# Turning the attention outputs by identity products before the output projection

**Profiler page.** The page is one execution under the profiler, slowest core; times in us unless marked ns, Lnnn a source line. Parts: engine busy times, 40 slices in busy tenths (PEclk is TensorE's granted clock), DMA queues, the critical chain, the costliest instruction groups (busy, mean ns, idle before and its releaser), DMA issues.

```text
span 141.8 us, 2513 instructions; the slowest of 8 cores (137.4 to 141.8 us)
## 1 busy us (share of the span) xinstructions
PE 101.7 (72%) x902; PEld 95.7 (67%) x902; DVE 99.7 (70%) x229; ACT 30.4 (21%) x91; POOL 68.4 (48%) x125
## 2 busy tenths in 40 slices
PE   7867967042000059989899669999983999999992
PEld 7855956021000059979798559999873999989981
DVE  0013671799999999999999799989999211175252
ACT  3001343320011021521420325252300001052200
POOL 3000240998769988799459992442893000100000
PEclk9999999755555555999999995699997579999999
DMA  4992519473799899100000000014000000100001
GB/s 87 197 285 96 104 12 224 72 194 71 194 268 282 271 357 365 49 0 0 0 5 0 0 2 0 0 35 158 0 0 0 5 0 0 42 0 5 0 0 37
DMA packets 10679, 12.11 MB, mean 85 GB/s; under 512 B 6956, under 2 KB 9132, under 8 KB 10284
## 3 DMA queue, kind: packets, MB, share of 16 engines
q1 hardware_dynamic: 9548, 10.58, 26.6%
q10 hardware_dynamic: 1120, 1.39, 3.6%
HBM read 10.70 MB, written 1.27 MB: 84 GB/s over the span
## 4 chain that ended last, share of the span: by engine, by line
DVE 46%; PE 29%; issue 14%; DMA 5%; ACT 2%; POOL 2%; SPq 1%; DVEq 0%; ACTq 0%; POOLq 0%
PE bank L445 25%; DVE S L1278 8%; DVE prod L1256 7%; DVE W L1262 6%; DMA patch_room<-w_patch 5%; DVE o_last L1226 5%; DVE terms L1271 4%; PE bank L626 3%; DVE dve_room L344 2%; DVE X L351 2%; DVE o_lane L1233 1%; DVE x L1122 1%; DVE newt L1160 1%; PE bank L685 1%; SPq L371 1%
## 5 line engine op out<-in xcount | busy, mean ns | idle before, releaser
L1025 POOL TENSOR_TENSOR read<-S,qdec 128x256 f32<-128x256 f32 x32 | 23.1, 732 | 12.8 <-DVE terms L1271 8.8
L445 PE MATMUL bank<-read,cst 128*128 128x128 f32 (+1 forms) x120 | 16.9, 310 | 17.0 <-POOL read L1033 17.0
L445 PEld LDWEIGHTS bank<-read,cst 128*128 128x128 f32 x120 | 16.5, 225 | 17.5 <-issue 16.6
L925 POOL TENSOR_TENSOR rstd<-vare,minus_half 72x2 f32<-72x2 f32 (+1 forms) x4 | 2.5, 632 | 28.5 <-DVE vare L1117 28.5
L675 PE MATMUL bank<-mean_w 128*128 128x128 f32 x94 | 13.4, 305 | 1.1 <-DVE mean_w L1090 1.1
L1256 DVE TENSOR_TENSOR prod<-S,X 128x512 f32<-128x512 f32 x16 | 13.5, 846 | 0.4
L675 PEld LDWEIGHTS bank<-mean_w 128*128 128x128 f32 x94 | 12.7, 218 | 1.1 <-DVE mean_w L1090 1.1
L445 PE MATMUL bank<-x,wu 128*128 128x144 f32 (+1 forms) x80 | 13.3, 331 | 0.3 <-DVE patch_room L1396 0.3
L445 PEld LDWEIGHTS bank<-x,wu 128*128 128x128 f32 x80 | 12.9, 235 | 0.6 <-DVE patch_room L1396 0.5
L1271 DVE TENSOR_TENSOR terms<-W,kend 128x512 f32<-128x512 f32 x16 | 13.0, 810 | 0.2
L1278 DVE TENSOR_REDUCE S<-terms 128x128 f32<-128x640 f32 x16 | 13.0, 811 | 0.1
(11 more groups left out here) (124 smaller groups left out, 186.1 us busy)
## 6 DMA issues: line engine op xcount, KB each, us to landing
wu<-w_up SPq DMA_DIRECT2D x1, 2048.0 KB, 14.9
wd<-w_down SPq DMA_DIRECT2D x1, 2048.0 KB, 20.8
wo<-w_out SPq DMA_DIRECT2D x1, 1024.0 KB, 8.5
wq_room<-comb_d SPq DMA_DIRECT2D x1, 648.0 KB, 4.5
patch_room<-w_patch ACTq DMA_DIRECT2D x2, 256.0 KB, 5.2
wsu<-w_shared_up SPq DMA_DIRECT2D x1, 512.0 KB, 15.4
patch_room<-patches SPq DMA_DIRECT2D x3, 144.0 KB, 5.6
kin<-k_d SPq DMA_DIRECT2D x1, 384.0 KB, 4.4
```

Of the source, the lines that this page charges most:

```text
L445: mm = pe.matmul(dst, l, r, start=(n == 0), stop=(n == len(pairs) - 1))
L1025: pool.tensor_tensor(read[:, c, dims], S[:, g, :, dims].rearrange("p r j -> p j r").unsqueeze(3) .to_broadcast([P, half, ROWS, C]), qdec[i ...
```

**Old kernel.**

| | before |
|---|---|
| time, median of 3 runs | 142.79 us (142.48 to 143.31) |
| the profiled execution's own time | 143.64 us |
| its span on the slowest core (core 0) | 141.8 us |
| spans of the 8 cores | 137.4 to 141.8 us |
| busy on core 0: PE, DVE, POOL, ACT | 101.7, 99.7, 68.4, 30.4 us |
| chain that ended last: DVE, PE, issue | 46%, 29%, 14% |

**Reference program.**

```python
def step(S, inp):
    q_t, k_t, v_t, a_t, b_t = inp
    Sk = jnp.einsum('bhij,bhj->bhi', S, k_t)
    a = a_t[..., None, None]
    b = b_t[..., None, None]
    S = a * (S - b * Sk[..., :, None] * k_t[..., None, :]) + b * v_t[..., :, None] * k_t[..., None, :]
    o = jnp.einsum('bhij,bhj->bhi', S, q_t)
    return (S, o)
_, outs = jax.lax.scan(step, S0, (qT, kT, vT, aT, bT))
out = jnp.moveaxis(outs, 0, 1).reshape(B, T, D)
return out @ Wout.T
...
h = _L0_tok_ref(x, L0_tok_W, L0_tok_b, L0_tok_pos_embd)
h = jnp.concatenate([h, txt], axis=1)
h = h + _L0_attn_ref(_layernorm(h, axis=-1), L0_attn_Wqkv, L0_attn_Wg, L0_attn_bg, L0_attn_Wb, L0_attn_bb, L0_attn_Wout)
h = h + _L0_ffn_ref(_layernorm(h, axis=-1), L0_ffn_router_w, ...)
```

**Modification.** The outputs are written to `o_lane` once, without masks. `heads_turned` multiplies slices of the identity matrix (the 32 columns of one batch's lanes) with `o_lane`, sixteen products for each tile (4 batches x 4 groups of rows), each into its own quarter of the partitions of bank 4. That makes 128 full rows of (row group, head, half), for 2 turns; ScalarE copies them to `o_heads`. `attention_out` then takes 2 passes for each block, 8 in all for both tiles, and `wo` has no copies and a quarter of the size. The places of some fillers move: ScalarE's and GpSimd's plans, the residual and norm of tile 0 by one or two gaps of the recurrence, and six instead of five down projections ahead of the turn of tile 1, with a seventh between the turn and the projection. The last chunk's readout waits for its state only.

```diff
-FIRST_DOWN = (4, 5, 0, 6, 1, 7, 2, 3, E)
-DOWN_BEFORE = 5
+FIRST_DOWN = (4, 5, 0, 6, 1, 2, 3, 7, E)
+DOWN_BEFORE = 6
...
-WARM_SUMS, WARM_OUT, WARM_NORM = 14, 14, 5
+WARM_SUMS, WARM_OUT, WARM_TURN, WARM_NORM = 14, 14, 3, 5
...
-PREPARE_PLAN = (1, 3, 3, 2, 2, 2, 1, 1, 0)
-
-ACT_PLAN = (0, 1, 0, 3, 5, 2, 1, 1)
-POOL_PLAN = (4, 3, 1, 0, 0, 1, 0, 0)
+PREPARE_PLAN = (1, 3, 3, 2, 2, 2, 1, 1, 2)
+
+ACT_PLAN = (1, 1, 1, 3, 4, 2, 1, 1)
+POOL_PLAN = (2, 3, 1, 0, 0, 1, 0, 0)
...
-        wo = sb("wo", [P, ROWS, D])
+        wo = sb("wo", [P, TURNS, D])
...
-        o_last = sb("o_last", [P, 2, ROWS, C])
-        o_lane = per_tile("o_lane", lambda i: [P, ROWS, B, STEPS[i]])
+        o_lane = per_tile("o_lane", lambda i: [P, ROWS, STEPS[i]])
+        o_heads = per_tile("o_heads", lambda i: [P, TURNS, TOK[i]])
...
-                if n or i:
+                if n:
                     pe.wait_ge(act_sums, SUM0[i] + n)
+                elif i:
+                    pe.wait_ge(act_turned, i)
...
+            def heads_turned(i):
+
+                pe.wait_ge(act_sums, SUM0[i] + len(SUMS[i]))
+                pe.wait_ge(dve_o, OLAST0[i] + CHUNKS[i] - SUM_END[i])
+                by_turn = bank[4][:, 0:TURNS * TOK[i]].rearrange("p (q b t) -> p q b t", q=TURNS, b=B)
+                rows = o_lane[i][:].rearrange("p (q r) t -> p q r t", r=QUADS)
+                for b in range(B):
+                    for r in range(QUADS):
+                        mm = pe.matmul(by_turn[r * QUAD:(r + 1) * QUAD, :, b], ident[:, b * QUAD:(b + 1) * QUAD],
+                                       rows[:, :, r], start=True, stop=True)
+                mm.then_inc(pe_turned, 1)
+
             def attention_out(i):
 
                 t = TOK[i]
-                pe.wait_ge(act_sums, SUM0[i] + len(SUMS[i]))
-                pe.wait_ge(dve_olane, OLAST0[i] + CHUNKS[i] - SUM_END[i])
+                pe.wait_ge(act_turned, i + 1)
                 if i == 0:
                     pe.wait_ge(ld_out, 16)
                 for blk in range(KD):
                     matmuls(bank[7][:, blk * t:(blk + 1) * t],
-                            [(wo[:, r, blk * P:(blk + 1) * P], o_lane[i][:, r].rearrange("p b t -> p (b t)"))
-                             for r in range(ROWS)], pe_wout if blk == KD - 1 else None)
+                            [(wo[:, n, blk * P:(blk + 1) * P], o_heads[i][:, n]) for n in range(TURNS)],
+                            pe_wout if blk == KD - 1 else None)
...
-                        pe.wait_ge(act_sums, SUM0[1] + len(SUMS[1]))
...
             warm(WARM_OUT)
+            heads_turned(0)
+            warm(WARM_TURN)
             attention_out(0)
...
             for n in range(DOWN_BEFORE):
                 down(n)
+            heads_turned(1)
+            down(DOWN_BEFORE)
             attention_out(1)
-            for n in range(DOWN_BEFORE, E):
+            for n in range(DOWN_BEFORE + 1, E):
                 down(n)
...
-                for batch in range(B):
-                    ins = act.activation(
-                        o_lane[i][:, :, batch, a * C:b * C].rearrange("p r (n c) -> p n r c", c=C),
-                        bank[4][:, 0:(b - a) * ROWS * C].rearrange("p (n r c) -> p n r c", r=ROWS, c=C), ACT.Copy,
-                        scale=batch_of[:, batch:batch + 1])
-                ins.then_inc(act_sums, 1)
+                act.activation(o_lane[i][:, :, a * C:b * C].rearrange("p r (n c) -> p n r c", c=C),
+                               bank[4][:, 0:(b - a) * ROWS * C].rearrange("p (n r c) -> p n r c", r=ROWS, c=C),
+                               ACT.Copy).then_inc(act_sums, 1)
+
+            def heads_turned(i):
+                act.wait_ge(pe_turned, i + 1)
+                act.activation(o_heads[i][:], bank[4][:, 0:TURNS * TOK[i]].rearrange("p (q t) -> p q t", q=TURNS),
+                               ACT.Copy).then_inc(act_turned, 1)
...
-            todo = [lambda: squares(1, 0), lambda: deviations(0), lambda: hidden(0), lambda: hidden(1),
+            todo = [lambda: heads_turned(0), lambda: squares(1, 0), lambda: deviations(0), lambda: hidden(0), lambda: hidden(1),
...
+            heads_turned(1)
             squares(1, 1)
...
-                    pool.wait_ge(dve_prod, g)
+                    if g < sum(CHUNKS) - 1:
+                        pool.wait_ge(dve_prod, g)
+                    else:
+                        pool.wait_ge(dve_S, g + 1)
...
             def outputs(i, c):
-                g = CHUNK0[i] + c
-                n = OLAST0[i] + c - SUM_END[i]
-                dve.wait_ge(pool_read, READS * (g + 1))
-                dve.tensor_reduce(o_last[:, n % 2], read[:, c].rearrange("p x r c -> p r c x"), AX.X, ALU.add).then_inc(dve_o, 1)
-
-            def lanes(i, c):
-
-                n = OLAST0[i] + c - SUM_END[i]
-                shape = [P, ROWS, B, C]
-                dve.wait_ge(dve_o, n + 1)
-                dve.tensor_tensor(o_lane[i][:, :, :, c * C:(c + 1) * C],
-                                  o_last[:, n % 2].unsqueeze(2).to_broadcast(shape),
-                                  batch_of.unsqueeze(1).unsqueeze(3).to_broadcast(shape), ALU.mult)\
-                   .then_inc(dve_olane, 1)
+                dve.wait_ge(pool_read, READS * (CHUNK0[i] + c + 1))
+                dve.tensor_reduce(o_lane[i][:, :, c * C:(c + 1) * C], read[:, c].rearrange("p x r c -> p r c x"), AX.X,
+                                  ALU.add).then_inc(dve_o, 1)
...
-            spread([lambda: outputs(0, 7), lambda: lanes(0, 7), lambda: outputs(0, 8),
-                    lambda: lanes(0, 8)],
-                   [(0, 8, 1), (0, 8, 3), (1, 0, 0), (1, 0, 0)])
+            spread([lambda: outputs(0, 7), lambda: outputs(0, 8)], [(0, 8, 1), (1, 0, 0)])
...
-            spread(parts, [(1, 1, 3), (1, 2, 0), (1, 2, 3), (1, 3, 0), (1, 3, 1), (1, 3, 2)]
-                   + ([(1, 3, 3)] * 3 + [(1, 3, 4)] * 4 + sorted(free(1, 4) * 3))[:len(parts) - 6])
+            spread(parts, [(1, 1, 2), (1, 1, 4), (1, 2, 1), (1, 2, 4), (1, 3, 0), (1, 3, 1)]
+                   + ([(1, 3, 2)] * 3 + [(1, 3, 3)] * 4 + sorted(free(1, 4) * 3))[:len(parts) - 6])
...
-                spread([lambda c=c: outputs(1, c), lambda c=c: lanes(1, c)], [(1, at, gap), (1, at, gap + 1)])
+                gaps[1][at][gap].append(lambda c=c: outputs(1, c))
...
-    w_lanes = np.broadcast_to(a(L0_attn_Wout).T.reshape(H, HALVES, ROWS, D)[None],
-                              (B, H, HALVES, ROWS, D)).reshape(P, ROWS, D)
+    w_turned = a(L0_attn_Wout).T.reshape(H, HALVES, TURNS, QUADS, D).transpose(3, 0, 1, 2, 4).reshape(P, TURNS, D)
```

More of the change, by code:

```diff
@@ L46 @@
 QUAD = H * HALVES
+QUADS = P // QUAD
+TURNS = ROWS // QUADS
 CHUNKS = tuple(s // C for s in STEPS)
@@ L72 @@
 C_GATE = C_IOTA + E
-C_BATCH = C_GATE + 2
-CONSTS = C_BATCH + B
+CONSTS = C_GATE + 2
 PIECES = 3
@@ L165, in fused_block @@
         heads_of = cst[:, C_HEADS:C_IDENT].rearrange("p (k h) -> p k h", k=KD)
-        batch_of = cst[:, C_BATCH:C_BATCH + B]
         h = per_tile("h", lambda i: [P, KD, TOK[i]])
@@ L291, in fused_block @@
             for n in ("k_stored", "q_stored", "v_stored", "k_in", "q_in", "v_in", "out_stored"))
-        (pe_patch, pe_mean, pe_var, pe_rstd, pe_k, pe_q, pe_gate, pe_v, pe_n2, pe_kk, pe_qk, pe_lane_rstd, pe_sums, pe_wout,
+        (pe_patch, pe_mean, pe_var, pe_rstd, pe_k, pe_q, pe_gate, pe_v, pe_n2, pe_kk, pe_qk, pe_lane_rstd, pe_sums, pe_turned, pe_wout,
          pe_router, pe_up, pe_down, pe_last_down, pe_h1) = (
             sem(n) for n in ("pe_patch", "pe_mean", "pe_var", "pe_rstd", "pe_k", "pe_q", "pe_gate", "pe_v", "pe_n2",
-                             "pe_kk", "pe_qk", "pe_lane_rstd", "pe_sums", "pe_wout", "pe_router", "pe_up", "pe_down",
+                             "pe_kk", "pe_qk", "pe_lane_rstd", "pe_sums", "pe_turned", "pe_wout", "pe_router", "pe_up", "pe_down",
                              "pe_last_down", "pe_h1"))
         (act_sq, act_rstd, act_k, act_q, act_v, act_ksq, act_qsq, act_lane_rstd, act_guard, act_tanh, act_gate, act_neg,
-         act_decay, act_sums, act_t9, act_hs, act_h1) = (
+         act_decay, act_sums, act_turned, act_t9, act_hs, act_h1) = (
             sem(n) for n in ("act_sq", "act_rstd", "act_k", "act_q", "act_v", "act_ksq", "act_qsq", "act_lane_rstd",
-                             "act_guard", "act_tanh", "act_gate", "act_neg", "act_decay", "act_sums", "act_t9",
+                             "act_guard", "act_tanh", "act_gate", "act_neg", "act_decay", "act_sums", "act_turned", "act_t9",
                              "act_hs", "act_h1"))
@@ L308, in fused_block @@
          dve_first, dve_A, dve_xk, dve_solve, dve_X, dve_PQ, dve_prod, dve_w, dve_terms, dve_S, dve_o,
-         dve_olane, dve_h1, dve_lg, dve_z9, dve_route, dve_comb, dve_hprod, dve_hw, dve_out, dve_scaled, dve_acc) = (
+         dve_h1, dve_lg, dve_z9, dve_route, dve_comb, dve_hprod, dve_hw, dve_out, dve_scaled, dve_acc) = (
```

(10 more changed lines are left out.)

**Predicted.** Bound by a chain of VectorE (recurrence, last reductions with masks), then TensorE alone (text output projection, three down projections); 1.55 + 0.5 + 2.5 + 1.6 = 6.2 us gained, forecast 136.5 us, range 134.3 to 139.3 us.

**Effect.** Faster: a run takes 5.5% less time than it did.

| | before | after |
|---|---|---|
| time, median of four executions each, same chip | 143.05 us | 135.68 us |
| time as a ratio to before, 95% interval | | 0.9445, 0.9342 to 0.9547 |
| span of the profiled execution, slowest core | 141.8 us | 134.4 us |
| spans of the 8 cores | 137.4 to 141.8 us | 131.0 to 134.4 us |

The kernel is 7.4 us faster by the medians; 136.5 us had been forecast, 134.3 to 139.3 us as the range. In some executions of a program the cores of one die run longer at a lower clock, as in one of the changed kernel's here (138.8 us): the medians hold these executions, the ratios leave them out. By the ratio the gain is 7.9 us. The profiled execution of the changed kernel took 136.6 us, three others 134.7, 134.8 and 135.1 us.

The account below looks back on a forecast made before the run.

Parts of the forecast that it names:

- the places of the fillers: Moved ScalarE and GpSimd work in the recurrence: the prediction has no term for it, so nothing in the sum.
- VectorE's masks: Masking products leave VectorE: 1.55 us for three after the last reductions, 0.5 us for three inside the recurrence.
- The identity products: Sixteen products, 32 records, in front of the text tile's projection: 1.6 us added, from 16 similar records in 0.78 us.
- The projection with its turn: Text tile's products, ScalarE's copy and 8 records: 3.2 us at full clock, taken as 4.0 for 6.55, gain 2.5 us.
- The down projections: One instead of three behind the output projection: 2 x 0.98 us saved, 0.4 us sticking out of ScalarE's copy, gain 1.6 us.
- The clock: TensorE in the new text projection stage: part runs at a fallen clock, so 4.0 us instead of 3.2 us.
- The strongest case against: Emptier TensorE's clock falls longer over expert passes and last stage: about 8 us cost, near 144.5 us; slower given 0.03.
- The last stage: Last text stage, a queue of matmuls at full clock: should merely move earlier, no gain of its own.

**Why the prediction was right.**

**The main cause.** Between VectorE's last output reduction (or mask) and the mean of the text tile, TensorE does 8 projection records instead of 32, has one expert down projection behind them instead of three, and pays 0.65 us for the identity products: 6.73 us became 3.70 us on the cores with full clock. On core 0, the slowest in the profiled execution of either kernel, where the clock had fallen as well, 9.47 us became 3.69 us. With the 24 records put back into the changed kernel the mean began 2.8 us later (83.9 us after the start of the recurrence instead of 81.1 us) and the time rose from 0.9445 to 0.9679 of the kernel before. Three more things came on top: the masks, the moved fillers, and the clock.

**The sum against the runs.** At full clock the mean of the text tile began 87.4 us after the start of the recurrence before (median of the four cores that kept it) and 81.1 us after, 6.3 us sooner. The tail, as the stretch from the last reduction or mask to the mean is called here, gives 3.0 us of it. The masks gave 2.05 us and the places of the fillers 1.5 us, each measured by putting it back alone; the three add to 6.6 us, 0.3 us too much. The excess lies between the last state and the last reduction, which came 1.0 us closer together, while the masks put back cost 1.3 us there. Something of the change costs VectorE time in that stretch. A candidate is the last chunk's readout, which GpSimd now starts earlier: on core 0 its products run beside VectorE's, whose next two took 1.12 and 1.09 us instead of 0.90 and 0.67 us. It was not put back alone, nor were the shorter projection of the image tile and ScalarE's masked copies; up to the last state, masks and fillers explain 2.2 of the 2.3 us, so little is left for the last two. The rest of the 7.4 us is the clock, and where each core happened to start.

**VectorE's masks: right in sum, by two errors that cancel.** Forecast were 1.55 us at the end and 0.5 us inside the recurrence, 2.05 us. Put back alone, they cost 2.05 us, split 1.3 and 0.8. Inside the recurrence the forecast was too careful. At the end the three put back took 1.21 us on core 0 instead of the 1.55 us that they had before, because the first of them met less of a GpSimd product.

**The identity products: sized too high.** They were put at 1.6 us from a row of matmuls with the same 32 columns of weights, 16 records in 0.78 us, and took 0.65 us. That row's products wrote one quarter of the partitions twice before they went to the next. These change the quarter with each product, and then they run side by side: with only the loop order exchanged, the same records took 1.37 us. The Trainium skill, TensorEngine Tiling (Array Packing), Key Properties, says that different tiles of the array can load weights and multiply in parallel; this trace agrees, with a factor of 2.1 for four quarters.

**The projection with its turn: right in kind, sized too high.** The forecast took 4.0 us for products, ScalarE's copy and projection in place of 6.55 us, and 0.4 us for a down projection sticking out. Measured from the first identity product to the end of the projection are 2.72 us (0.65 + 1.18 + 0.89), the down projection included: the copy, 0.38 us, hides under it entirely. The 8 records were put at 1.0 us and took 0.89 us.

**The down projections: right.** Forecast 1.6 us; with their places put back alone the stage grew by 1.53 us.

**The clock: the step that missed.** The forecast let part of the new stage run at a fallen clock, because the old projection had run at a granted clock of 0.56 on core 0. After the change no core falls there. On four of the eight cores it had fallen before (to the lower of its two levels, 1.2 GHz, with 0.56 as the mean over the projection of core 0), around the start of the projection that followed TensorE's wait of 2.29 us. With eight idle matmuls in that wait the kernel before kept full clock on all eight cores and took 140.4 us instead of 142.6 us (ratio 0.985, 0.978 to 0.992). So about 2 us of the old time came from the fall, and the change removed it: TensorE's longest wait there is now 0.65 to 1.46 us, by core, and sixteen down-projection records follow it directly, then the identity products. The stage kept full clock on all 40 profiled cores of the changed kernel and of its four variants with six down projections ahead of the turn; with five ahead it fell on one core of eight. The strongest case against, a clock that falls for longer in an emptier TensorE, 144.5 us, did not occur: over the expert passes of the text's recurrence the clock fell on one core instead of six (on three in the kernel before with the wait filled, which is the same up to there, so chance has a part in it). That case was also priced low: by the ratio of clocks, 14 us of matmuls at 0.56 come to 11 us more, not 8. The Trainium skill, TensorE: Matmul & The Clock Gate, What's actually happening, says that the gate follows how busy TensorE has been recently; that fits a fall behind a wait that filler matmuls prevent. Why it meets only some of the cores with the same wait, no run here shows.

**What was left out: the places of the fillers.** They were taken to be worth nothing. Put back alone they made the mean begin 1.5 us later: VectorE again waited 0.73 us for a small copy that stood behind another operation in ScalarE's queue, a product of 128x512 took 1.46 us instead of 0.74 us, and a norm 1.91 us instead of 0.80 us. In the time itself this hardly shows (ratio 0.951 against 0.944, with intervals that overlap).

**The last stage: right.** It moved as a block, 23.0 us from the mean to the end before and after.

So the mechanism was right, and that 136.5 us lay so close to 135.7 us is partly luck. The tail was forecast to give 4.1 us. At full clock it gave 3.0 us, and fillers that had been put at nothing made up for the difference with 1.5 us. On core 0 it gave 5.8 us, and the stages ahead of it 3.7 us against 2.05 us forecast, but the core started its recurrence 2.1 us later than before, which was no term of the forecast: 5.8 + 3.7 - 2.1 = 7.4 us. By the ratio of 0.9445 the changed kernel takes 134.9 us, 1.6 us less than the forecast.

**What to carry to other kernels.**

When few rows of the array do useful work because data lies on the wrong partitions, sixteen small identity products and one copy can be cheaper than passes over zeros: here 0.65 us and a hidden 0.38 us replaced 24 records of 0.11 us, 2.7 us, and the masks on another engine that fed them. Put independent work of the same engine under the copy, and keep out of the queue ahead of the next mean what is not needed for it; each down projection there takes 0.98 us, and with two more of them behind the projection and one fewer ahead of it the stage grew by 1.53 us. Price a small VectorE product in a crowded stretch by what GpSimd has left to do when it starts, as the next section shows, and not by its shortest time. Count stages from a common event on every core: the slowest core's own chain hid 2.1 us of the gain, because that core started its recurrence later.

**What the hardware showed that was not expected.**

- Small matmuls into different quarters of the output partitions overlap: 32 records in 0.65 us, against 1.37 us for the same ones in an order that stays in one quarter four products long.
- TensorE's granted clock fell (0.56 over the projection of core 0, the lower level being 1.2 GHz) on four of eight cores, from 1.1 us before to 1.0 us after the end of a wait of 2.29 us, and on none when matmuls without use filled the wait down to 0.56 us. With the down projections put back, waits of 1.46, 0.30 and 0.48 us stood close together, and it fell on one core of eight; four others had the same waits and kept it. With the masks put back, waits of 0.65 and 1.32 us on most cores, it fell on none.
- How long a VectorE product of two tiles took followed from what GpSimd had left to do. A masking product took 0.27 to 0.31 us where no GpSimd product was running at its start. Where one was, it ended 0.15 us after that one, whatever was left of it: so 19 of the 48 of the kernel before took 0.60 to 1.05 us, and 24 of the 48 of the kernel with the masks put back 0.31 to 1.02 us. The same holds for the two products of 128x512 on core 4: the one of 1.46 us and the one of 0.74 us both began during a GpSimd product, with 0.91 and 0.20 us of it left, and ended 0.55 and 0.54 us after it. In the kernel before, core 0, the second mask of the end (107.27 us, 0.61 us) ends at 107.88 us, 0.15 us after this row of GpSimd's at 107.73 us:

```profile
104.96 2.77 POOL L1042 TENSOR_TENSOR heads_room<-heads_room,wq_room 128x288 f32<-128x288 f32 x3
```

The Trainium skill, SBUF — State Buffer, SBUF: two separate sides, says that a VectorE operation with two inputs in SBUF and a GpSimd operation that reads SBUF lock a shared pair of ports against each other for a whole instruction; an end at a fixed distance behind GpSimd's agrees with that. No run here moved the GpSimd products away to test it.
